# Experts of one turn laid between the attention steps of the next, in a four-turn gated cross-attention kernel

## The chip, the cores and the metric

The kernel runs on one core of a Trainium2 chip. Its engines are TensorE (PE, matmuls; its weight loads are shown as PEld), VectorE (DVE), ScalarE (ACT), GpSimd (POOL) and SyncE (SP), which issues the DMAs of the loop. The metric is the device time of one execution in microseconds, the median over runs.

## The reference

The input x is (8, 256, 128) in fp32, and so is the context. Four sublayers are added one after the other, each scaled by the tanh of a gate:

```python
x = x + jnp.tanh(g_xattn[0]) * _L0_xattn_ref(_layernorm(x, axis=-1), ctx_1024, ctx_1024, ...)
x = x + jnp.tanh(g_ffn[0]) * _L0_ffn_ref(_layernorm(x, axis=-1), ...)
x = x + jnp.tanh(g_xattn[1]) * _L1_xattn_ref(_layernorm(x, axis=-1), ctx_1024, ctx_1024, ...)
x = x + jnp.tanh(g_ffn[1]) * _L1_ffn_ref(_layernorm(x, axis=-1), ...)
```

The first is softmax attention with 16 heads of 8 (keys and values from the context). The second is two layers of local attention, 8 heads of 64 with a window of 64, each followed by a gated feed-forward. The third is a causal linear attention with 16 heads. The fourth is the mixture of experts, which the change is about: 32 experts with 64 hidden features, all of them computed for every token and weighted by a router that keeps 8, and a shared expert.

```python
aff = jax.nn.sigmoid(logits)
top_v, top_i = jax.lax.top_k(aff, K)
top_w = top_v / (jnp.sum(top_v, axis=-1, keepdims=True) + 1e-09)
w_full = w_full.at[jnp.arange(T)[:, None], top_i].set(top_w)
shared = jnp.dot(silu(jnp.dot(x, Wg_s) + bg_s) * (jnp.dot(x, Wu_s) + bu_s), Wd_s) + bd_s
gate = silu(jnp.einsum('th,ehi->eti', x, Wg) + bg[:, None, :])
up = jnp.einsum('th,ehi->eti', x, Wu) + bu[:, None, :]
down = jnp.einsum('eti,eih->eth', gate * up, Wd) + bd[:, None, :]
routed = jnp.einsum('te,eth->th', w_full, down)
```

## The kernel before

The batch of 8 is worked in four turns of two sequences, 512 tokens (four tiles of 128). Activations stand transposed, features on partitions and tokens along the free dimension. Each engine has a hardware loop over the four turns. At the end of a turn every engine drains, SP waits for all, clears the semaphores and opens the next turn, so nothing of a turn overlaps another but the load of the next inputs.

A turn goes: the front (transposes of inputs, layer norm, projections of keys, values and queries, which are split into bf16 parts and stacked); the first attention (matmuls of scores L662, maxima L1395 on VectorE, scores again less the maximum L689, exponential L1121, values L703); a round trip through DRAM that puts heads in order (order_dram, written at L459 and read at L462); the local layers, whose first matmul is the projection L758; the linear attention; the router, from the matmul of logits L993 and its exponential L1266 to the weights L1664; the experts; the last addition L1691, transposes L1051, copies L1283 and the store L470.

Experts are taken in 16 pairs, two experts filling 128 partitions, and a 17th step for the shared expert. A pair is four 512-column matmuls: gate L1007, up L1010, the weights L1014 (a bf16 selector matmul that spreads two rows of router weights, held as three bf16 parts in `wS`, over 64 partitions each) and down L1020, with L1022 for the shared one. ScalarE takes the silu of gate (L1279), VectorE multiplies it with up (L1677) and with the weights (L1684). PSUM banks 2/5 (gate), 3/6 (up) and 4/7 (weights) alternate, bank 0 collects down. The fp32 matmuls run in two passes each, so the profile shows two per program line and tile.

SP issues, in a turn: eight small DMAs `lq<-mxT` (maxima to rows of the query stack, in four groups of two), the two order round trips, the next loads, the store. `arena` in names of tiles is a shared pool of SBUF in which many tiles lie.

## Time and profile before

| | |
|---|---|
| median of the runs | 1327.37 us (1324.64 to 1338.22, 3 runs) |
| profiled execution | 1328.78 us, of which the span of the trace is 1326.7 us |
| TensorE clock granted, mean | 0.882 |
| PE / PEld busy | 1034.8 us (78%) / 627.6 us (47%) |
| DVE, ACT, POOL busy | 715.6 us (54%), 549.7 us (41%), 227.0 us (17%) |
| chain that ended last | PE 64%, DVE 21%, ACT 7%, issue 5%, DMA 2% |
| DMA | 15.87 MB, 12 GB/s in the mean |

Busy time is what an engine spent in instructions, as a share of the span. Rows of the timeline begin with start and duration in microseconds; engine, line, operation, and target<-source with shape and type follow, and in brackets the idle time of the engine before it and what released it. The granted clock is a share of TensorE's full speed (1.00 is 2.4 GHz, 0.50 is 1.2 GHz). A fused row with x2 covers both passes of a matmul.

### The profile page before, as it was taken

What the parts mean: (1) busy time and instruction counts of PE and PEld (TensorE: products, weight loads), DVE (VectorE), ACT (ScalarE), POOL (GpSimd) and SP (SyncE); (2) the same over time, 40 slices, a digit from 0 to 9 for tenths busy, and PEclk for the clock granted to TensorE, in tenths of its full rate; (3) what the DMA queues carried; (4) which work ended last, traced back from release to release, by engine and by line L of the source; (5) the groups of instructions that cost most, each with busy time, mean ns of one, the idle gap of its engine ahead of it and who ended that gap; (6) DMA issues with size and microseconds to landing.
All of it is one profiled execution on the core that took longest, in us unless ns stands there. A gap on an engine that the chain in (4) does not pass through costs nothing.

```text
span 1326.7 us, 17282 instructions
## 1 busy us (share of the span) xinstructions
PE 1034.8 (78%) x6580; PEld 627.6 (47%) x6580; DVE 715.6 (54%) x1512; ACT 549.7 (41%) x1062; POOL 227.0 (17%) x248
## 2 busy tenths in 40 slices
PE   4668888779766888878966688787895668887798
PEld 3335646534433564643443356464344335655443
DVE  4736374465474737455446373745555556474544
ACT  3454444422444454432245345443224633643332
POOL 4013040210101305030010230403001032131100
PEclk9678989979877998987966699898797869989979
DMA  8120000000001000000000100000000010000000
GB/s 239 40 33 1 1 0 1 1 0 1 11 3 33 1 1 0 1 0 0 1 11 3 32 1 1 0 1 0 0 1 11 8 28 1 1 1 1 0 0 9
DMA packets 51507, 15.87 MB, mean 12 GB/s; under 512 B 36109, under 2 KB 50128, under 8 KB 51408
## 3 DMA queue, kind: packets, MB, share of 16 engines
q1 hardware_dynamic: 50308, 14.42, 4.7%
q8 instruction: 58, 0.95, 0.3%
q14 instruction: 41, 0.34, 0.1%
q10 hardware_dynamic: 972, 0.16, 0.1%
q0 software_dynamic: 128, 0.01, 0.0%
HBM read 12.29 MB, written 2.10 MB: 11 GB/s over the span
## 4 chain that ended last, share of the span: by engine, by line
PE 64%; DVE 21%; ACT 7%; issue 5%; DMA 2%; ACTq 1%; PEldq 0%; SPq 0%; POOL 0%; DVEq 0%
PE bank L758 5%; PE bank L1007 5%; PE bank L1010 5%; PE bank L1020 4%; PE bank L850 4%; DVE mx L1395 3%; PE bank L810 3%; PE bank L836 3%; PE bank L921 3%; PE bank L582 3%; PE bank L881 2%; PE bank L851 2%; PE bank L662 2%; DVE mx L1492 2%; PE bank L703 2%
## 5 line engine op out<-in xcount | busy, mean ns | idle before, releaser
L528 POOL TENSOR_TENSOR arena<-arena,rot 128x256 f32<-128x256 f32 x64 | 51.3, 802 | 550.5 <-ACT arena L1160 550.5
L758 PE MATMUL bank<-w_qkv,hT 128*128 128x512 f32 x192 | 106.6, 702 | 26.3 <-DVE hT L1425 23.7
L1279 ACT ACTIVATE arena<-bank,vcol 128x512 f32<-128x512 f32 (+1 forms) x68 | 46.7, 687 | 143.5 <-PE bank L1007 143.4
L1677 DVE SCALAR_TENSOR_TENSOR arena<-bank,vcol,arena 128x512 f32<-128x512 f32 (+1 forms) x68 | 51.0, 750 | 82.6 <-PE bank L1010 73.6
L1395 DVE TENSOR_REDUCE mx<-bank 128x2 f32<-128x512 f32 x128 | 82.3, 686 | 22.9 <-PE bank L662 22.5
L1121 ACT ACTIVATE PT<-bank 128x512 f32<-128x512 f32 x128 | 70.8, 595 | 39.3 <-PE bank L689 38.6
L758 PEld LDWEIGHTS bank<-w_qkv,hT 128*128 128x128 f32 x192 | 41.3, 225 | 79.1 <-issue 59.1
L1160 ACT ACTIVATE arena<-bank 128x512 f32<-128x512 f32 x64 | 37.9, 593 | 98.2 <-PE bank L758 98.0
L1492 DVE TENSOR_REDUCE mx<-bank 128x2 f32<-128x384 f32 (+1 forms) x96 | 53.2, 597 | 44.8 <-PE bank L810 44.8
L1217 ACT ACTIVATE PT<-bank 128x320 f32<-128x320 f32 x128 | 48.8, 433 | 64.8 <-PE bank L836 64.8
L1007 PE MATMUL bank<-nT,w_g 128*128 128x512 f32 x128 | 71.5, 642 | 0.0
L850 PE MATMUL bank<-PT,lv 128*65 128x192 f32 x256 | 65.4, 337 | 5.5 <-ACT PT L1217 5.5
L1010 PE MATMUL bank<-nT,w_u 128*128 128x512 f32 x128 | 69.3, 624 | 0.0
L1363 DVE TENSOR_TENSOR arena<-arena,qk_in 128x512 f32<-128x512 f32 x64 | 49.9, 821 | 30.6 <-ACT qk_in L1147 30.6
L1505 DVE RECIPROCAL rsum<-bank 128x4 f32<-128x4 f32 x64 | 11.5, 180 | 99.6 <-PE bank L864 98.7
L1020 PE MATMUL bank<-arena,w_d 128*128 128x512 f32 x128 | 65.1, 594 | 0.0
L921 PE MATMUL bank<-nT,w 128*128 128x256 f32 (+1 forms) x192 | 49.3, 394 | 9.1 <-DVE nT L1543 9.1
L542 POOL TENSOR_TENSOR arena<-kv_c 128x1024 f32<-128x1024 f32 x16 | 31.1, 1975 | 147.7 <-PE bank L881 147.7
L703 PE MATMUL bank<-PT,arena 128*32 128x128 f32 x1024 | 47.3, 306 | 11.3 <-ACT oraw L1134 10.6
L790 PE MATMUL bank<-cf,arena 128*128 128x128 f32 x256 | 40.0, 296 | 20.2 <-DVE arena L1363 20.2
L530 POOL TENSOR_TENSOR arena<-arena,rot 128x256 f32<-128x256 f32 x64 | 55.6, 868 | 0.0
L810 PE MATMUL bank<-arena,lq 64*128 64x192 f32 (+1 forms) x512 | 53.7, 345 | 0.0
(224 smaller groups left out, 2176.4 us busy)
## 6 DMA issues: line engine op xcount, KB each, us to landing
w_qkv<-in_L_ffn_wqkv SPq DMA_DIRECT2D x2, 768.0 KB
x_tok<-in_x SPq DMA_DIRECT2D x5, 256.0 KB, 2.9
c_tok<-in_ctx SPq DMA_DIRECT2D x5, 256.0 KB, 3.2
order_dram<-att SPq DMA_DIRECT2D x16, 64.0 KB, 3.7
x_tok<-order_dram SPq DMA_DIRECT2D x8, 128.0 KB, 2.1
out<-o_out SPq DMA_DIRECT2D x4, 256.0 KB, 3.9
cb<-in_c_bf SPq DMA_DIRECT2D x1, 960.0 KB, 7.4
w<-in_L_ffn_w SPq DMA_DIRECT2D x2, 341.0 KB
```

Source lines behind the costliest of these rows:

```text
L530: nc.gpsimd.tensor_tensor(qk_s[:, m, :, h2:LD], qk[:, m, :, 0:h2], tab[:, :, h2:LD].to_broadcast([128, LH, h2]), ALU.mult)\
L703: last = mm(bank[7][32 * ps:32 * ps + VW, 128 * g:128 * g + 128], va[:, 8 * (TPB * (t // TPB) + kt) + 4 * g + ps, e, :], P[:, 128 * ps:128 ...
L758: mm(bank[proj[n % 6]][:, :], hT[:, :, :].rearrange("p b n -> p (b n)")[:, 128 * t:128 * t + 128], w_qkv[:, l, INNER * part:INNER * part + ...
L810: last = mm(o[e][:, w * j:w * j + w], lq[r, p0 + j, q0:q0 + 128], lkT[r, p0 + j, q0 - WIN * t:q0 + 128], start=False, stop=j == per - 1, s ...
L850: mm(o[:, 0:192], lv[:, TPB * bb, h, :], P[:, 0:192], start=True, stop=True)
L921: last = mm(bank[ffb[b][c]][0:w, N * half:N * half + N], w_1[:, l, at:at + w], nT[:, cols(b)], start=True, stop=True)
L1007: mm(bank[2 + 3 * (n % 2)][0:m, :], gw, nT[:, :], start=True, stop=True).then_inc(s_e_gate, 1)
L1010: mm(bank[3 + 3 * (n % 2)][0:m, :], uw, nT[:, :], start=True, stop=True).then_inc(s_e_up, 1)
L1020: mm(bank[0][:, :], w_d[:, n, :], hm[:, n % 2, :], start=False, stop=False).then_inc(s_e_down, 1)
L1121: A(PT[:, n % 4, :, :].rearrange("p a b -> p (a b)"), bank[4 + n % 3][:, :], ACT.Exp, scale=float(DH) ** -0.5).then_inc(s_a_exp, 1)
L1395: V.tensor_reduce(mx[:, t, 8 * e + 2 * pp:8 * e + 2 * pp + 2], bank[n % 3][:, :].rearrange("p (a k) -> p a k", a=2), AX_X, ALU.max).then_i ...
L1492: V.tensor_reduce(mx[:, TPB * bb + t, h0:min(h0 + 2 * per, H):2], bank[mring[n % 4]][:, 0:w * per].rearrange("p (h k) -> p h k", h=per), A ...
```

## The change

The loops are gone: every engine's program is written out for four turns, semaphores only count up (`of(s, n)` gives the value for a turn), and the drains, clears and the turn opening are dropped. `pair_turn(i)` returns the pieces of turn i, and the code beneath it calls them. `until(step)` turns the expert work into a counter: `fill(k)` runs half steps up to k of the 35. An even half step is a gate matmul (bank 2), an odd one the up matmul (bank 1) and the down matmul of the pair before (bank 0). In turns 1 to 3, the front runs the first two half steps of the turn before, `attention(before)` runs steps 2 to 8 among the score matmuls, one more per attention step s from 0 to 16 (9 to 25 in all), and the rest in one piece before `result_A(0)`. The last addition, transposes, copies and store of turn i stand behind that. The last turn's 35 half steps run alone at the end.

The transposes of the next turn's inputs, its centring, variance and normalisation activations move into the tail of `linear`; `xT` is doubled. The first attention has fewer banks: 3 and 4 for scores, 5 and 6 for scores less maximum, where each had a ring of three.

The weights' matmul is gone, with the selector constants (960 KB of constants become 448 KB) and the split of the weights. The weights, times 0.5, are written to `w_dram` (32 x 512, 64 KB) and read back pair by pair into four buffers `wb`, each read a broadcast of 2 rows over 128 partitions (256 KB). The read for pair n+4 waits until pair n's gate has been weighted. Silu becomes tanh: with z = gate + bias, silu(z)·w is (tanh(z/2) + 1)·z·(w/2), in three VectorE operations where there were two. The core of the diff, with SP first, then the attention steps and the experts on TensorE, ScalarE and VectorE:

```diff
+                def weights_written():
+
+                    sp.wait_ge(s_weights_out, of(s_weights_out, 2))
+                    sp.dma_start(w_dram[:, :], wH[:, :]).then_inc(s_w_written, 16)
+                    sp.wait_ge(s_w_written, of(s_w_written, 16))
+
+                def weights_spread(n):
+
+                    if n >= WB:
+                        sp.wait_ge(s_e_gate_weighted, of(s_e_gate_weighted, n - WB + 1))
+                    sp.dma_start(wb[:, n % WB, :], w_dram[2 * n:2 * n + 2, :].unsqueeze(1).to_broadcast([2, I, TOK]))\
+                      .then_inc(s_w_spread[n % WB], 16)
...
+            turns = [pair_turn(i) for i in range(TURNS)]
+            for i in range(TURNS):
+                for t in range(T):
+                    turns[i]["max_rows"](t)
+                    if i > 0:
+                        for n in ((4, 5, 6), (7, 8), (9, 10), (11, 12))[t]:
+                            turns[i - 1]["weights_spread"](n)
+                turns[i]["order_heads"](0)
+                if i > 0:
+                    for n in (13, 14, 15):
+                        turns[i - 1]["weights_spread"](n)
+                turns[i]["order_heads"](1)
+                if i > 0:
+                    turns[i - 1]["store"]()
+                if i + 1 < TURNS:
+                    turns[i]["load_next"]()
+                turns[i]["weights_written"]()
+                for n in range(WB):
+                    turns[i]["weights_spread"](n)
+            for n in range(WB, PAIRS):
+                turns[TURNS - 1]["weights_spread"](n)
+            turns[TURNS - 1]["store"]()
+            sp.wait_ge(s_stored, 16 * TURNS)
...
+                    experts(8)
+                    for s in range(PAIRS_A + 1):
+                        if s < PAIRS_A:
+                            score_A(s)
+                        experts(9 + s)
+                        if s < PAIRS_A - 8:
...
-                    if n <= PAIRS:
-                        gate_up(n)
-                        if n < PAIRS:
-                            weights(n)
-                    if n == 2:
-                        down(0)
-                    down(n - 1)
...
+                    if k % 2 == 0 and n <= PAIRS:
+                        w = w_g[:, 2 * n:2 * n + 2, :].rearrange("p e i -> p (e i)") if n < PAIRS else w_gs[:, 0, :]
+                        if n >= 1:
+                            pe.wait_ge(s_e_tanh, of(s_e_tanh, n))
+                            pe.wait_ge(s_e_gate_weighted, of(s_e_gate_weighted, n))
+                        else:
+                            pe.wait_ge(s_normal, of(s_normal, 6 * NB))
+                        mm(bank[2][0:m, :], w, nT[:, :], start=True, stop=True).then_inc(s_e_gate, 1)
+                    if k % 2 and n <= PAIRS:
+                        w = w_u[:, 2 * n:2 * n + 2, :].rearrange("p e i -> p (e i)") if n < PAIRS else w_gs[:, 1, :]
+                        if n >= 1:
+                            pe.wait_ge(s_e_hidden, of(s_e_hidden, n))
+                        else:
+                            pe.wait_ge(s_logits_exp, of(s_logits_exp, 1))
+                        mm(bank[1][0:m, :], w, nT[:, :], start=True, stop=True).then_inc(s_e_up, 1)
+                    if k % 2 and n >= 1:
+                        mm(bank[0][:, :], w_d[:, n - 1, :], hm[:, (n - 1) % 2, :], start=False, stop=False).then_inc(s_e_down, 1)
+                    if k == STEPS - 1:
+                        pe.wait_ge(s_e_hidden, of(s_e_hidden, PAIRS + 1))
+                        mm(bank[0][:, :], w_ds[:, :], hm[0:I, PAIRS % 2, :], start=False, stop=True).then_inc(s_e_down, 1)
...
+                        A(th[0:m, n % 2, :], bank[2][0:m, :], ACT.Tanh, bias=vhalf[0:m, v:v + 1], scale=0.5)\
+                            .then_inc(s_e_tanh, 1)
...
+                            dve.wait_ge(s_w_spread[n % WB], of(s_w_spread[n % WB], 16 * (n // WB + 1)))
+                            V.scalar_tensor_tensor(out=gw[:, n % 2, :], in0=bank[2][:, :], scalar=vcol[:, v:v + 1],
+                                                   in1=wb[:, n % WB, :], op0=ALU.add, op1=ALU.mult).then_inc(s_e_gate_weighted, 1)
+                        else:
+                            V.tensor_scalar(gw[0:m, n % 2, :], bank[2][0:m, :], vcol[0:m, v:v + 1], 0.5,
+                                            ALU.add, ALU.mult).then_inc(s_e_gate_weighted, 1)
+                    if k % 2 and n <= PAIRS:
+                        v = V_BU + n if n < PAIRS else V_BUS
+                        dve.wait_ge(s_e_gate_weighted, of(s_e_gate_weighted, n + 1))
+                        V.scalar_tensor_tensor(out=gw[0:m, n % 2, :], in0=th[0:m, n % 2, :], scalar=1.0,
+                                               in1=gw[0:m, n % 2, :], op0=ALU.add, op1=ALU.mult).then_inc(s_e_silu, 1)
+                        dve.wait_ge(s_e_silu, of(s_e_silu, n + 1))
+                        dve.wait_ge(s_e_up, of(s_e_up, n + 1))
+                        if n >= 2:
+                            dve.wait_ge(s_e_down, of(s_e_down, n - 1))
+                        V.scalar_tensor_tensor(out=hm[0:m, n % 2, :], in0=bank[1][0:m, :], scalar=vcol[0:m, v:v + 1],
+                                               in1=gw[0:m, n % 2, :], op0=ALU.add, op1=ALU.mult).then_inc(s_e_hidden, 1)
```

On SP, a turn's row of DMAs was this in the loop (`lq<-mxT` are the maxima, `order_dram` the round trips):

```order
L452 DMA lq<-mxT 3x8x128 x8
L459 DMA order_dram<-att 128x16x8 x2
L462 DMA x_tok<-order_dram 128x2x128
L459 DMA order_dram<-att 128x16x8 x2
L462 DMA x_tok<-order_dram 128x2x128
```

From the weights of one turn to the first round trip of the next it is now (`w_dram` and `wb` are the weights' way to DRAM and back):

```order
L487 DMA w_dram<-arena 32x512
L494 DMA wb<-w_dram 128x1x512 x4
L459 DMA lq<-mxT 3x8x128 x2
L494 DMA wb<-w_dram 128x1x512 x3
L459 DMA lq<-mxT 3x8x128 x2
L494 DMA wb<-w_dram 128x1x512 x2
L459 DMA lq<-mxT 3x8x128 x2
L494 DMA wb<-w_dram 128x1x512 x2
L459 DMA lq<-mxT 3x8x128 x2
L494 DMA wb<-w_dram 128x1x512 x2
L466 DMA order_dram<-att 128x16x8 x2
L469 DMA x_tok<-order_dram 128x2x128
```

Behind it stand the last three spreads, then the second round trip. The maxima and the first round trip now queue behind spreads that wait for a free buffer.

On VectorE the first attention was reductions in groups of eight, each followed by a split of the maxima:

```order
L1395 TENSOR_REDUCE mx<-bank 128x2 x8
L1336 CAST mx_p<-mx 128x2x8
L1338 TENSOR_TENSOR mx_r<-mx,mx_p 128x16
L1340 CAST mx_p<-mx_r 128x2x8
L1342 TENSOR_TENSOR mx_p<-mx_r,mx_p 128x2x8
L1395 TENSOR_REDUCE mx<-bank 128x2 x8
```

Now the experts of the turn before stand between them. L1908 weights the gate (it reads `wb`), L1916 and L1922 are the silu and the product with up, L1589 the reductions:

```order
L1908 SCALAR_TENSOR_TENSOR arena<-bank,vcol,wb 128x512
L1589 TENSOR_REDUCE mx<-bank 128x2 x2
L1916 SCALAR_TENSOR_TENSOR arena<-arena 128x512
L1922 SCALAR_TENSOR_TENSOR arena<-bank,vcol,arena 128x512
L1589 TENSOR_REDUCE mx<-bank 128x2 x2
```

So a reduction stands behind a weighting that needs its spread. On TensorE the steps of the first attention were scores less maximum (L689), scores (L662), values (L703):

```order
L689 MATMUL bank<-lq,arena 128x128 x8
L662 MATMUL bank<-arena,lq 128x256 x4
L703 MATMUL bank<-PT,arena 32x128 x8
L689 MATMUL bank<-lq,arena 128x128 x8
L662 MATMUL bank<-arena,lq 128x256 x4
```

Now each step also holds half a pair (gate L1105; up L1112 with the down L1114 of the pair before):

```order
L750 MATMUL bank<-lq,arena 128x128 x8
L1105 MATMUL bank<-nT,w_g 128x512
L722 MATMUL bank<-arena,lq 128x256 x4
L765 MATMUL bank<-PT,arena 32x128 x8
L750 MATMUL bank<-lq,arena 128x128 x8
L1112 MATMUL bank<-nT,w_u 128x512
L1114 MATMUL bank<-arena,w_d 128x512
L722 MATMUL bank<-arena,lq 128x256 x4
```

## Rows read from the trace of the kernel before

**Rows 1.** Windows: us; PE, PEld, DVE, ACT, POOL busy; PEclk; DMA share; GB/s

```profile
364.70:404.20 39.50, 26.05 (x457) 13.94 (x456) 24.84 (x53) 21.14 (x43) 0.00 (x0) 0.77 0.06 6
412.60:579.00 166.40, 135.43 (x849) 91.37 (x850) 93.95 (x188) 78.68 (x159) 44.39 (x44) 0.92 0.02 5
690.30:729.80 39.50, 26.80 (x399) 14.85 (x401) 24.84 (x53) 19.47 (x38) 0.00 (x0) 0.66 0.01 3
666.00:690.30 24.30, 16.15 (x114) 13.86 (x115) 10.39 (x37) 12.69 (x19) 4.25 (x5) 0.72 0.06 14
```

**Rows 2.** Timeline of one expert pair, all engines

```profile
626.02 1.02 PE L1007 MATMUL bank<-nT,w_g 128*128 128x512 f32 x2
...
626.88 1.02 PE L1010 MATMUL bank<-nT,w_u 128*128 128x512 f32 x2
...
627.08 0.69 ACT L1279 ACTIVATE arena<-bank,vcol 128x512 f32<-128x512 f32 x1 [2.11 <-PE bank L1007]
...
627.74 0.38 PE L1014 MATMUL bank<-wS,cb 96*128 96x512 bf16 x1
...
627.99 0.75 DVE L1677 SCALAR_TENSOR_TENSOR arena<-bank,vcol,arena 128x512 f32<-128x512 f32 x1 [1.32 <-PE bank L1010]
...
628.82 1.02 PE L1007 MATMUL bank<-nT,w_g 128*128 128x512 f32 x2
```

**Rows 3.** Timeline: logits' exponential, the next turn's first projection, the last down matmul

```profile
285.41 0.28 ACT L1266 ACTIVATE arena<-bank 128x128 f32<-128x128 f32 x1 [1.61 <-PE bank L993]
...
412.68 1.19 PE L758 MATMUL bank<-w_qkv,hT 128*128 128x512 f32 x1 [2.10 <-DVE hT L1425]
...
611.32 0.28 ACT L1266 ACTIVATE arena<-bank 128x128 f32<-128x128 f32 x1 [1.18 <-PE bank L993]
...
742.17 1.19 PE L758 MATMUL bank<-w_qkv,hT 128*128 128x512 f32 x1 [2.10 <-DVE hT L1425]
...
942.32 0.28 ACT L1266 ACTIVATE arena<-bank 128x128 f32<-128x128 f32 x1 [1.18 <-PE bank L993]
...
1068.64 1.19 PE L758 MATMUL bank<-w_qkv,hT 128*128 128x512 f32 x1 [2.09 <-DVE hT L1425]
...
1268.50 0.28 ACT L1266 ACTIVATE arena<-bank 128x128 f32<-128x128 f32 x1 [1.61 <-PE bank L993]
...
1320.81 1.12 PE L1022 MATMUL bank<-arena,w_ds 64*128 64x512 f32 x2
```

**Rows 4.** DMA packets of 372:377 (maxima) and 404:408 (order read), with issues

```profile
q1 hardware_dynamic: 54, 0.01, 1.1%
...
lq<-mxT SPq DMA_DIRECT2D x2, 6.0 KB
...
q1 hardware_dynamic: 272, 0.13, 11.0%
...
x_tok<-order_dram SPq DMA_DIRECT2D x1, 128.0 KB, 2.0
```

**Rows 5.** Windows (columns as in rows 1), where DMAs run at their highest rates

```profile
15.00:16.00 1.00, 0.00 (x0) 0.00 (x0) 0.96 (x3) 0.00 (x0) 1.00 (x3) 1.00 0.96 392
422.00:424.00 2.00, 1.33 (x4) 0.53 (x4) 0.56 (x1) 0.86 (x4) 0.06 (x1) 1.00 0.84 251
```

**Rows 6.** Groups by line, ScalarE: count, busy us, mean ns, idle before

```profile
L1093 ACT ACTIVATE cT<-bank 128x512 f32<-128x512 f32 x4 | 2.4, 597 | 4.6 <-PE bank L598 4.6
L1078 ACT ACTIVATE ln_sq<-bank 128x256 f32<-128x256 f32 x48 | 18.0, 384 | 64.1 <-PE bank L582 62.9
```

**Rows 7.** Timeline of turn 1: router weights ready, their transposes copied

```profile
614.71 0.29 DVE L1664 TENSOR_TENSOR arena<-arena,tinv 128x128 f32<-128x128 f32 x1
...
617.25 0.57 ACT L1273 ACTIVATE wT<-bank 32x512 f32<-32x512 f32 x1
```

**Rows 8.** Chain that ended last, turn 2: the order round trip

```profile
729.47 4.25 DMA order_dram<-att
...
733.73 2.11 DMA x_tok<-order_dram
```

More of the change, by code:

```diff
@@ L676, in score_A @@
+                    max_transposed(t, range(t, t + 1), 7)
                 def score_A(s):
@@ new lines, in _ @@
+            turns = [pair_turn(i) for i in range(TURNS)]
+            turns[0]["inputs_turned"]()
+            turns[0]["centre_inputs"]()
+            turns[0]["var_inputs"]()
+            for i in range(TURNS):
+                before = turns[i - 1] if i else None
+                turns[i]["front"](before)
+                turns[i]["attention"](before)
+                turns[i]["local"](before)
+                turns[i]["linear"](turns[i + 1] if i + 1 < TURNS else None)
+            last = turns[TURNS - 1]
@@ L1056, in _ @@
+            last["fill"](2)
+            last["weights_turned"]()
+            last["bias_started"]()
+            last["fill"](STEPS)
+            last["final_turned"]()
         @block.scalar
@@ new lines, in pair_turn @@
+                return dict(inputs_copied=inputs_copied, norm_inputs=norm_inputs, front=front, attention=attention,
+                            local=local, linear=linear, fill=until(step), weights_copied=weights_copied,
+                            final_stored=final_stored)
+            turns = [pair_turn(i) for i in range(TURNS)]
+            act.preload_act_table_set("natural_log_exp_and_others")
+            turns[0]["inputs_copied"]()
+            turns[0]["norm_inputs"]()
+            act.preload_act_table_set("exp_and_others")
@@ L1287, in _ @@
+            for i in range(TURNS):
+                before = turns[i - 1] if i else None
+                turns[i]["front"](before)
+                turns[i]["attention"](before)
+                turns[i]["local"]()
+                turns[i]["linear"](turns[i + 1] if i + 1 < TURNS else None)
+            last = turns[TURNS - 1]
+            last["fill"](2)
+            last["weights_copied"]()
+            last["fill"](STEPS)
+            last["final_stored"]()
         @block.vector
@@ L1698 @@
+            turns = [pair_turn(i) for i in range(TURNS)]
+            turns[0]["inputs_streamed"]()
+            for i in range(TURNS):
+                before = turns[i - 1] if i else None
+                turns[i]["front"](before)
+                turns[i]["attention"](before)
+                turns[i]["local"]()
+                turns[i]["linear"](turns[i + 1] if i + 1 < TURNS else None)
+            last = turns[TURNS - 1]
+            last["fill"](STEPS)
+            last["final"]()
 _OUT = ((B, N, D), "float32")
```

1993 lines of the change are left out of this document (1031 added, 962 removed).

## The prediction

> **What bounds the kernel now.** I read the windows first, by stage, because the change lays one stage over another. In the first attention of turns 1 and 2 no engine is full: TensorE has 26 of 39.5 us, VectorE 24.8, ScalarE about 20, and the granted clock is 0.77 and 0.66; in the local layers TensorE has 135 of 166 us at 0.92 [rows 1]. Then the timeline of the experts. There a pair begins every 2.80 us (626.02 to 628.82). TensorE never waits: gate, up and down, about 0.86 each (626.02 to 626.88, the second half of a 1.02 row is hidden), and 0.22 to 0.38 for the weights' matmul L1014, while VectorE has 0.75 and 0.69, ScalarE 0.69 [rows 2]. So the stages are complementary: attention waits on links between engines, the experts are TensorE bound. Last, the anchors: from the exponential of the router logits (L1266) to the next turn's first local projection (L758) takes 127.3, 130.9 and 126.3 us, 384.4 in three turns, 29% of the span; that stretch holds everything the change overlaps. In the last turn nothing follows, and 52.8 us after its exponential the last down matmul L1022 starts, 53.4 with its 1.12 [rows 3].
>
> **The new resource.** The change overlaps engines' work, but it also swaps the weights' matmul (hidden in TensorE's queue, 0.38) for a DMA per pair: 2 rows of 2 KB spread over 128 partitions, 256 KB, sixteen a turn, 64 in all. The trace has no such transfer. What it has is how transfers split. Two 3-row DMAs (lq<-mxT) made 54 packets, 2 x (24 + 3); the 128-row read of order_dram, 256 rows of 512 bytes, made 272, 256 + 16 [rows 4]. I read the extra packets as one for each DMA engine used: 3 for an outer size of 3, 16 for 128. The source of a spread has an outer size of 2 (two experts), and 2 is all it shares with the 128 partitions of its target. So I take two engines, 131,072 bytes on each. This speaks against the change. The Trainium skill, page DMA: Bandwidth & Descriptors, section "Why a DMA increments its semaphore by 16 and not by 1", states that the number of engines is the largest count up to 16 that divides the slowest dimension of both sides; the trace agrees, with 3 for the 3-row transfers, and by that rule the sum is the forecast below, without it rival 1.
>
> Rate of one engine, from two windows: the loads at 15:16 moved 392 GB/s at a share of 0.96 of 16, 25.5 GB/s each, and the 512 byte rows at 422:424 251 GB/s at 0.84, 18.7 each [rows 5]. A spread takes 131,072/25.5 = 5.1 us by the one and 7.0 by the other. Its rows are 2 KB, nearer to the long loads: 24 GB/s, **5.5 us a spread**. Both ends stay for the range. Four buffers let four wait in line, so landings come every 5.5 us, whatever the engines could do. A pair in the sum thus costs 5.5 us where it cost 2.8, though beside 39.5 us of attention.
>
> **The change part by part** (turn 1; the others alike).
> (a) The next turn's centring, squares and normalisation stand in the tail of linear, some ahead of the logits. On ScalarE the cT copy 0.60, two squares of 0.38 and four normalisation activations of the same size [rows 6] come to 2.9; with 0.3 of links and variance matmul, the exponential moves from 611.3 to 614.6. The same work is gone from the front, so the stretch pays only this 3.3 once.
> (b) Weights: before, they are ready at 614.71 + 0.29, 3.7 after the exponential [rows 7]; now at 618.3. Four transposes 0.7, two copies at up to 0.57 [rows 7] put together with links at 1.1: 620.1. The write of 64 KB to DRAM: above a 128 KB read (2.11) it lies at 2.1, a scattered write of two 64 KB took 4.25 [rows 8]; I take 2.6, near the compact one: 622.7. The read back: a 128 KB one has 2.11 of which 0.5 is bytes (131,072/251 GB/s), so 1.6 of latency [rows 5, 8], and 5.5: **the first spread lands at 629.8**, 15.2 after the exponential. That is not VectorE's bound: its front (splits of K and q; 10.39 us busy from 666.0 to 690.3 [rows 1]) fills the same time and is done near 630.
> (c) Spreads 1 to 12 land 5.5 apart: the twelfth at 695.8. Attention itself, 39.5 us plus interleaved work, does not last so long, and waits: a DVE row that lacks its spread stands in order before the reductions that attention needs. The two order round trips share SP and these engines: order_heads(0) stands behind spreads 10 to 12 and holds 13 to 15 behind its wait. Its write lands about 1 after the twelfth (696.8); the read's issue 0.5, then latency 1.6 and 5.5 put spread 13 at 704.5 (8.7 later, not 5.5), and spread 15 at 715.5.
> (d) After the last spread: gate's weighting 0.75, shared gate matmul 1.02, tanh 0.69, three DVE operations at 0.75, down 1.02 [rows 2], 5.7 with 0.4 of links: 721.6. (e) Final, order and the layer norm until the first projection: before, from the last landing at 735.84 (733.73 + 2.11) to 742.17, 6.3 [rows 3, 8]; with 0.4 for the last of final, 6.7: 728.3.
> The stretch from 611.3 is 117.0 where the mean before is 128.1: −11.1, three times: **−33**.
> (f) The last turn's pairs have no attention beside them. First spread 15.2 after 1268.5 (here (a) costs nothing, the front nothing): 1283.7; the fifteenth, all in a row, 82.5 later, 1366.2; (d) 6.1: 1372.3, where before it was 1321.9 [rows 3]: **+50.4**.
> Costed at nothing: the turn boundary's drains and clears (their time is in the stretch before, between last down and first transpose; they vanish inside it), the fewer constants (loaded while the first matmuls' weights load), more DVE operations (three of 0.75 instead of 0.75 and 0.69: 0.8 more a pair), and single buffered gate and up banks. All three are covered by the 5.5 us pace; without this cover they are priced in rival 1.
> Sum: −33 + 50.4 = +17.4 on the profiled span 1326.7: 1344.1; with its own 2.1 outside the span 1346.2. That execution, 1328.78, lies 1.4 above the median of the runs shown: **1345 us**. One us of spread is worth 64 us in all; I use total = 1345 + 64 x (R − 5.5), and 1327 is met at R = 5.2.
>
> **Rival 1, sixteen engines (or different pairs of engines at a time).** Then a spread is 262,144/392 GB/s = 0.7 us of bytes [rows 5] and hidden, and the change does what its interleaving suggests. The loop from the first reduction to the last down has at least TensorE's 26.05 + 16 x 2.56 = 67 us [rows 1, 2], at most 39.5 + 50 = 89.5 without any overlap; waits in attention are two thirds filled by half pairs, so 80. A turn: 3.3 (a), 17.5 of front and router, 80, 6.9 of end: 107.7 for 128.1, −20.4, three times −61. In the last turn the single banks chain gate 1.02, tanh 0.69, three DVE 0.75: two pairs in 6.0, 3.0 a pair for 2.8; starting at 1279.3 it ends at 1330.2, +8.3. Net −53: 1327.4 − 54 = **1273**. For it: nothing in the trace is a broadcast from 2 rows. Against it: the packet counts [rows 4].
> **Rival 2, a slower pace.** Two engines at 512-byte rate, 7.0 us: 1345 + 96 = **1441**; R 6.2 gives 1390. The broadcast reads one 2 KB row 64 times, and order's transfers share the queue. Also here: TensorE, sparsely fed while it waits for spreads, keeps the clock of 0.66 to 0.77 [rows 1] (half speed parts of the time), by which the pairs of the last turn at 2 x 2.56 = 5.1 are still just under the pace: the clock alone decides only from R below 5.1.
> **Rival 3, the pace at its best.** R = 5.1, or spreads that start a little earlier: 1345 − 26 = **1319 to 1322**, no measurable change or just faster. For it the 25.5 GB/s were read at 15:16 with longer rows; against it, no room for the gap between two transfers.
>
> **How the numbers follow.** About 1% is what a measurement can tell from no change, below 1314 and above 1341. Forecast (two engines, R 5.2 to 5.9, 1325 to 1370) 0.55; rival 1 0.18; rival 2 0.17; rival 3 0.10. Slower: forecast 0.35 (R above 5.44), rival 2 0.15. Same: forecast 0.17, rival 3 0.06, rival 2 0.02. Faster: rival 1 0.18, rival 3 0.04, forecast 0.03 (an overlap better than taken in (c)). Range: to 1270 it takes in rival 1's own value, to 1390 R = 6.2; what lies beyond is under 0.2. As both signs hold much, the forecast's own range is 1320 to 1370.
>
> **What would show it.** Right: the spreads (wb<-w_dram) have 128 + 2 packets and land 5.5 us apart; the weighting on VectorE waits on DMA wb, with the most idle time of any group; the last turn takes 104 us from logits exponential to last down, for 53; the stretch to the first projection is 117 for 128. Step (b) is wrong if the first landing is not 15 us after the exponential, (c) if order_heads(0) costs nothing between spreads 12 and 13. Spreads with 128 + 16 packets, no idle on wb and pairs of 3.0 us in the last turn mean rival 1. Spreads of 6.5 or more mean rival 2, and so would a clock near 0.5 in the loop. The prediction fails above all if the engine count is misread: it carries 72 us between forecast and rival 1.

## The result and the profile after

| | |
|---|---|
| median of the runs | 1380.93 us (1379.51 to 1382.46, 4 runs) |
| before, beside it | 1327.09 us (1324.64 to 1338.22, 4 runs) |
| ratio | 1.039, interval 1.033 to 1.045 |
| span of the profiled execution | 1380.4 us, before 1326.7 |

The kernel became slower by 54 us; the forecast was 18. The sign held, and the wide range to 1390; the size did not. It was three times too small, and 1381 lies outside the forecast's own range of 1320 to 1370.

The page of the changed kernel, its busy times, its chain by engine, its group of the weighting on VectorE, and its order write among the DMA issues:

```profile
PE 1064.6 (77%) x6500; PEld 621.7 (45%) x6500; DVE 763.8 (55%) x1569; ACT 545.2 (39%) x1060; POOL 226.1 (16%) x248
...
PE 55%; DVE 22%; DMA 11%; ACT 7%; issue 4%; ACTq 0%; SPq 0%; POOL 0%; DVEq 0%
...
L1908 DVE SCALAR_TENSOR_TENSOR arena<-bank,vcol,wb 128x512 f32<-128x512 f32 x64 | 47.8, 746 | 146.0 <-DMA wb<-w_dram 85.4
...
order_dram<-att SPq DMA_DIRECT2D x16, 64.0 KB, 11.4
```

DMA rose from 2% to 11% of the chain, nearly all of it the spreads. The weighting L1908 is what waits: 146 us of idle time before it, 85.4 of them for a spread. (It is not the largest idle time of any group, as the prediction's sign had it: ScalarE's tanh L1431 has 163.8.) The order write takes 11.4 us to land where it took 3.7.

The anchors answer to [rows 3], in the same order (L1419 is the logits' exponential, L842 the projection, L1117 the last down matmul):

```profile
290.90 0.28 ACT L1419 ACTIVATE arena<-bank 128x128 f32<-128x128 f32 x1
...
417.31 1.19 PE L842 MATMUL bank<-w_qkv,hT 128*128 128x512 f32 x1 [1.24 <-DVE hT L1615]
...
619.77 0.28 ACT L1419 ACTIVATE arena<-bank 128x128 f32<-128x128 f32 x1
...
745.01 0.67 PE L842 MATMUL bank<-w_qkv,hT 128*128 128x512 f32 x1 [1.66 <-DVE hT L1615]
...
947.43 0.28 ACT L1419 ACTIVATE arena<-bank 128x128 f32<-128x128 f32 x1
...
1074.62 1.19 PE L842 MATMUL bank<-w_qkv,hT 128*128 128x512 f32 x1 [1.24 <-DVE hT L1615]
...
1275.33 0.28 ACT L1419 ACTIVATE arena<-bank 128x128 f32<-128x128 f32 x1 [1.18 <-PE bank L1091]
...
1374.66 1.18 PE L1117 MATMUL bank<-arena,w_ds 64*128 64x512 f32 x2
```

From them the 53.7 us of span fall into four parts. Exponential to projection, called the stretch below: 126.4, 125.2 and 127.2, where it was 127.3, 130.9 and 126.3; together −5.6. Projection to the next exponential: 10.6 more in four turns, 9.8 of it in the three with a tail for the next turn. The last turn, from exponential to the start of the last down matmul: 99.3 for 52.3, +47.0. The start, up to the first projection: 87.4 for 85.6, +1.8. So the overlap of three turns gained nothing (they cost 4.2 with the tails), and the uncovered last turn cost 47.

In the last turn the cause stands in the timeline of VectorE, its first two weightings:

```profile
1290.52 0.75 DVE L1908 SCALAR_TENSOR_TENSOR arena<-bank,vcol,wb 128x512 f32<-128x512 f32 x1 [11.51 <-DMA wb<-w_dram]
1295.73 0.75 DVE L1908 SCALAR_TENSOR_TENSOR arena<-bank,vcol,wb 128x512 f32<-128x512 f32 x1 [2.95 <-DMA wb<-w_dram]
```

The first comes 15.2 us after the exponential, and then all sixteen stand 5.19 to 5.23 apart, each behind the first with about 2.95 of waiting for its spread. The DMA view of 1310 to 1350 shows how it is carried:

```profile
q1 hardware_dynamic: 997, 2.01, 13.1%
```

40 us at 5.22 a spread are 7.66 spreads; 997 packets are 130 each, 128 rows and 2. The share of 13.1% is 2.1 of 16 engines. They move 50 GB/s: 131,072 bytes on each of two in 5.22 us are 25.1 GB/s each, nearly the rate of the long loads in [rows 5] (25.5). By the rule of the Trainium skill that the prediction cited (page DMA: Bandwidth & Descriptors, section "Why a DMA increments its semaphore by 16 and not by 1") the engines are the largest count up to 16 that divides the slowest dimension of both sides, here two; the trace agrees, with 2 packets beyond the 128.

In turns 1 to 3 the picture is another. VectorE's weightings in turn 1, numbers 0, 1, 2 and then 12 to 15:

```profile
642.68 0.65 DVE L1908 SCALAR_TENSOR_TENSOR arena<-bank,vcol,wb 128x512 f32<-128x512 f32 x1
...
652.27 0.75 DVE L1908 SCALAR_TENSOR_TENSOR arena<-bank,vcol,wb 128x512 f32<-128x512 f32 x1 [4.13 <-PE bank L1105]
...
663.34 0.75 DVE L1908 SCALAR_TENSOR_TENSOR arena<-bank,vcol,wb 128x512 f32<-128x512 f32 x1 [1.06 <-PE bank L1105]
...
716.60 0.75 DVE L1908 SCALAR_TENSOR_TENSOR arena<-bank,vcol,wb 128x512 f32<-128x512 f32 x1 [2.20 <-ACT arena L1431]
...
722.96 0.75 DVE L1908 SCALAR_TENSOR_TENSOR arena<-bank,vcol,wb 128x512 f32<-128x512 f32 x1 [3.23 <-DMA wb<-w_dram]
728.16 0.75 DVE L1908 SCALAR_TENSOR_TENSOR arena<-bank,vcol,wb 128x512 f32<-128x512 f32 x1 [2.94 <-DMA wb<-w_dram]
733.50 0.75 DVE L1908 SCALAR_TENSOR_TENSOR arena<-bank,vcol,wb 128x512 f32<-128x512 f32 x1 [3.08 <-DMA wb<-w_dram]
```

The first stands 22.9 us after the exponential, not 15.2, and has no idle time on a spread. Up to number 12 no row waits for one; where there is idle time, it is mostly for the gate matmul or the tanh. Only the last three wait for DMA. SP's issue of spreads 11 and 12, and two pieces of the chain that ended last, show why these three are late:

```profile
698.90 1.11 SPq L494 DMA_DIRECT2D wb<-w_dram  x2
...
703.86 10.81 DMA order_dram<-att
...
716.20 17.18 DMA wb<-w_dram
```

The order write is issued 4.5 us behind spreads 11 and 12 and lands after 10.8 us, about what these two take at 5.2 each; with sixteen engines it takes 3.7 (below). SP waits for it before it issues spreads 13 to 15, which then come 5.2 to 5.3 apart. What held the first weighting is in the waits of VectorE from 619.8 to 643 (us in total, times, longest):

```profile
DVE arena L1523 <- PE bank L702: 7.7, 1, 7.7
```

L702 is the q projection of the next turn's attention. TensorE has it behind the transposes of the key stacks (L678) and the bias matmul (L1133):

```profile
631.47 1.95 PE L678 MATMUL bank<-cb,arena 128*128 128x128 bf16 x16 [0.26 <-ACT arena L1233]
633.35 2.07 PE L1133 MATMUL bank<-wT,b_d 32*128 32x512 f32 x2
635.35 2.08 PE L702 MATMUL bank<-w_a,arena 128*128 128x128 f32 x8
```

And between 643 and 703 TensorE is nearly full (53.25 of 60 us), where before attention alone had 26 of 39.5 [rows 1]:

```profile
643.00:703.00 60.00, 53.25 (x413) 24.53 (x414) 42.94 (x80) 23.98 (x44) 1.50 (x1) 0.88 0.11 41
```

### The profile page after: what moved, and what is told of

Its sections match the earlier page's. It is cut to its first block, busy times and chain, and to the rows that moved or that the text cites. A ratio compares the mean times of both kernels' runs of the same rounds, so it can differ in the third digit from the quotient of the medians.

```text
span 1380.4 us, 17182 instructions
## 1 busy us (share of the span) xinstructions
PE 1064.6 (77%) x6500; PEld 621.7 (45%) x6500; DVE 763.8 (55%) x1569; ACT 545.2 (39%) x1060; POOL 226.1 (16%) x248
## 4 chain that ended last, share of the span: by engine, by line
PE 55%; DVE 22%; DMA 11%; ACT 7%; issue 4%; ACTq 0%; SPq 0%; POOL 0%; DVEq 0%
DMA wb<-w_dram 10%; PE bank L842 5%; PE bank L940 4%; PE bank L900 3%; PE bank L1011 3%; PE bank L926 3%; PE bank L1105 3%; PE bank L1112 3%; PE bank L630 2%; PE bank L971 2%; PE bank L1114 2%; PE bank L765 2%; PE bank L722 2%; PE bank L941 2%; DVE mx L1718 2%
## 5 line engine op out<-in xcount | busy, mean ns | idle before, releaser
L572 POOL TENSOR_TENSOR arena<-arena,rot 128x256 f32<-128x256 f32 x64 | 50.8, 794 | 640.2 <-ACT arena L1306 640.1
L1908 DVE SCALAR_TENSOR_TENSOR arena<-bank,vcol,wb 128x512 f32<-128x512 f32 x64 | 47.8, 746 | 146.0 <-DMA wb<-w_dram 85.4
L842 PE MATMUL bank<-w_qkv,hT 128*128 128x512 f32 x192 | 103.9, 687 | 23.5 <-DVE hT L1615 20.8
L1431 ACT ACTIVATE arena<-bank,vhalf 128x512 f32<-128x512 f32 (+1 forms) x68 | 46.7, 686 | 163.8 <-PE bank L1105 163.8
L1105 PE MATMUL bank<-nT,w_g 128*128 128x512 f32 x128 | 75.2, 671 | 38.2 <-DVE arena L1908 38.2
L1589 DVE TENSOR_REDUCE mx<-bank 128x2 f32<-128x512 f32 x128 | 81.9, 684 | 13.3 <-PE bank L722 13.3
L1112 PE MATMUL bank<-nT,w_u 128*128 128x512 f32 x128 | 78.7, 701 | 6.0 <-DVE arena L1922 6.0
L1114 PE MATMUL bank<-arena,w_d 128*128 128x512 f32 x128 | 73.8, 662 | 0.0
L842 PEld LDWEIGHTS bank<-w_qkv,hT 128*128 128x128 f32 x192 | 40.2, 219 | 73.7 <-issue 54.1
L1731 DVE RECIPROCAL rsum<-bank 128x4 f32<-128x4 f32 x64 | 11.5, 180 | 99.9 <-PE bank L954 99.1
L722 PE MATMUL bank<-arena,lq 64*128 64x256 bf16 x256 | 40.3, 309 | 19.9 <-DVE mx L1589 18.8
L1922 DVE SCALAR_TENSOR_TENSOR arena<-bank,vcol,arena 128x512 f32<-128x512 f32 (+1 forms) x68 | 51.0, 751 | 6.6 <-PE bank L1112 4.3
## 6 DMA issues: line engine op xcount, KB each, us to landing
order_dram<-att SPq DMA_DIRECT2D x16, 64.0 KB, 11.4
```

Source lines behind the costliest of these rows:

```text
L722: last = mm(bank[3 + e][:, 256 * ps:256 * ps + 256], qS[r, p, 128 * t:128 * t + 128], kS[r, p, N * (t // TPB):N * (t // TPB) + N], start=p ...
L842: mm(bank[proj[n % 6]][:, :], hT[:, :, :].rearrange("p b n -> p (b n)")[:, 128 * t:128 * t + 128], w_qkv[:, l, INNER * part:INNER * part + ...
L1105: mm(bank[2][0:m, :], w, nT[:, :], start=True, stop=True).then_inc(s_e_gate, 1)
L1112: mm(bank[1][0:m, :], w, nT[:, :], start=True, stop=True).then_inc(s_e_up, 1)
L1114: mm(bank[0][:, :], w_d[:, n - 1, :], hm[:, (n - 1) % 2, :], start=False, stop=False).then_inc(s_e_down, 1)
L1589: V.tensor_reduce(mx[:, t, 8 * e + 2 * pp:8 * e + 2 * pp + 2], bank[3 + e][:, :].rearrange("p (a k) -> p a k", a=2), AX_X, ALU.max).then_i ...
```

## Experiments

The theory after this trace: two engines pace the uncovered last turn, and in the interleaved turns they only delay the last three pairs; the rest of a turn's stretch is set by TensorE's work and the order of the front. Its rival is the prediction's own picture, in which spreads pace the whole loop.

**Sixteen engines (a_sixteen).** Each spread becomes two DMAs whose source and target begin with a dimension of 64 (semaphore values doubled to match).

```diff
-                    sp.dma_start(wb[:, n % WB, :], w_dram[2 * n:2 * n + 2, :].unsqueeze(1).to_broadcast([2, I, TOK]))\
-                      .then_inc(s_w_spread[n % WB], 16)
+                    for e in range(2):
+                        sp.dma_start(wb[I * e:I * e + I, n % WB, :], w_dram[2 * n + e:2 * n + e + 1, :].to_broadcast([I, TOK]))\
+                          .then_inc(s_w_spread[n % WB], 16)
```

> Each spread is issued as two DMAs, one per expert, whose source and target both have an outer size of 64; same bytes, same waits. Theory (two engines pace only what has no other bound): the changed kernel's pairs of the last turn came 5.22 us apart behind the DMA and would come about 3.4 apart by its single banks, -29, and the first one 4.5 earlier; in turns 1 to 3 the attention steps are bound by TensorE and only the last three pairs waited for spreads (9.3 us of waits) with an order write of 10.8 us ahead: -8 to -10 a turn. In all 1381 - 60 = 1321 us (1313 to 1332). Rival 1 (the DMA pace governs the whole interleaved loop, as the prediction had it): 1275 to 1290. Rival 2 (the bytes cost what they cost, on however many engines): 1370 or more.

Measured: 1320.59 us, ratio to before 0.994 (0.992 to 0.996), 60 less than the changed kernel. The order write is back at its old time, and a spread, now two DMAs of 128 KB, lands in 3.0 us (issues on the page):

```profile
wb<-w_dram SPq DMA_DIRECT2D x128, 128.0 KB, 3.0
order_dram<-att SPq DMA_DIRECT2D x16, 64.0 KB, 3.7
```

The DMA view of 1262 to 1300, in the last turn, has 13.1 spreads (3.43 MB) in 2100 packets. That is 160 each, twice 64 rows and 16, where it was 128 and 2. By the prediction's own reading of such packets [rows 4] the spreads now run on sixteen engines:

```profile
q1 hardware_dynamic: 2100, 3.43, 29.7%
```

Its anchors in turn 1 and the last turn (L1420 exponential, L843 projection, L1118 last down):

```profile
610.76 0.28 ACT L1420 ACTIVATE arena<-bank 128x128 f32<-128x128 f32 x1
...
729.55 1.19 PE L843 MATMUL bank<-w_qkv,hT 128*128 128x512 f32 x1 [1.38 <-DVE hT L1616]
...
1249.32 0.28 ACT L1420 ACTIVATE arena<-bank 128x128 f32<-128x128 f32 x1 [1.18 <-PE bank L1092]
...
1312.78 1.12 PE L1118 MATMUL bank<-arena,w_ds 64*128 64x512 f32 x2 [1.17 <-DVE arena L1923]
```

The interleaved stretch is 118.8 for 125.2, the last turn 63.5 for 99.3. In the interleaved turns the first weighting stands at 22.9 again and the intervals from weighting to weighting up to number 12 are the same to 0.1 (9.6, 11.1, 5.9, 4.6, 5.2, 5.9, 6.1, 5.6, 5.4, 5.4, 4.8, 4.5 in turn 1; only the fourth of the first stretch differs, 4.6 for 3.0), while the last three fell from 6.4, 5.2 and 5.3 to 4.3, 2.8 and 3.2. So the two-engine pace was not what set the first twelve intervals. In the last turn pairs alternate 2.8 and 3.2. Rival 1 of the prediction (1273) falls as well: with sixteen engines the change brings 0.6%, not 4%.

**The last turn alone (i_last_sixteen).** The changed kernel with that edit in the last turn only.

```diff
+                    if i == TURNS - 1:
+                        for e in range(2):
+                            sp.dma_start(wb[I * e:I * e + I, n % WB, :], w_dram[2 * n + e:2 * n + e + 1, :].to_broadcast([I, TOK]))\
+                              .then_inc(s_w_spread[n % WB], 16)
+                    else:
...
-                            dve.wait_ge(s_w_spread[n % WB], of(s_w_spread[n % WB], 16 * (n // WB + 1)))
+                            dve.wait_ge(s_w_spread[n % WB], of(s_w_spread[n % WB], (32 if i == TURNS - 1 else 16) * (n // WB + 1)))
```

> The changed kernel, where only the last turn's spreads are issued as two DMAs on one expert each (outer size 64); turns 1 to 3 keep the one DMA with an outer size of 2. It splits what a_sixteen gave (60 us) between the uncovered last turn and the interleaved ones. Theory: the last turn's stretch from exponential to last down goes from 99.3 to 63.5 as in a_sixteen, 36 us: about 1345; the other 24 are the last three pairs of each interleaved turn. Rival (the two-engine spreads of turn 3's interleaving also shift work into the last turn, or the three turns hold most of it): above 1355.

Measured: 1345.16 us, 1.013 (1.010 to 1.017). Of the 60 us that two engines cost, 36 lie in the last turn and 24 in the three interleaved ones.

**Two banks in the last turn (b_last_double).** On top of sixteen engines.

```diff
+                    two = 1 if i == TURNS - 1 else 0
+                    gb, ub = ((2, 4)[n % 2], (1, 3)[n % 2]) if two else (2, 1)
...
-                        if n >= 1:
-                            pe.wait_ge(s_e_tanh, of(s_e_tanh, n))
-                            pe.wait_ge(s_e_gate_weighted, of(s_e_gate_weighted, n))
+                        if n > two:
+                            pe.wait_ge(s_e_tanh, of(s_e_tanh, n - two))
+                            pe.wait_ge(s_e_gate_weighted, of(s_e_gate_weighted, n - two))
```

> a_sixteen, and in the last turn gate and up matmuls alternate between two banks each (2/4, 1/3), as the kernel before did. Theory (the single banks chain gate, tanh and the three VectorE operations at about 3.4 us a pair, TensorE alone needs 2.6 to 2.8): 16 pairs by 0.6 to 0.7, 10 us less than a_sixteen, about 1311. Rival (TensorE or the landings bound the last turn already): no difference over 3 us.

Measured: 1313.99 us, 0.988 (0.985 to 0.990), 6.6 less. Pairs come 2.57 apart, as in these rows of VectorE:

```profile
1280.80 0.75 DVE L1917 SCALAR_TENSOR_TENSOR arena<-bank,vcol,wb 128x512 f32<-128x512 f32 x1 [0.31 <-ACT arena L1438]
1283.37 0.75 DVE L1917 SCALAR_TENSOR_TENSOR arena<-bank,vcol,wb 128x512 f32<-128x512 f32 x1 [0.31 <-ACT arena L1438]
```

The theory held, its 3.4 us for single banks was too much (3.0 by the measurement, as the prediction had it). The pair without the weights' matmul is 0.23 shorter than in [rows 2], yet the last turn still takes 56.3 against 52.3. Of these 4.0, the first weighting has 2.9: with the way over DRAM it stands 11.0 us after the exponential, where in the kernel before it stood at 8.1 (1276.62).

**Two banks for the pairs behind attention too (e_end_double).**

```diff
-                    two = 1 if i == TURNS - 1 else 0
-                    gb, ub = ((2, 4)[n % 2], (1, 3)[n % 2]) if two else (2, 1)
+                    two = 1 if i == TURNS - 1 or n >= 13 else 0
+                    gb, ub = ((2, 5)[n % 2], (1, 6)[n % 2]) if two else (2, 1)
```

> b_last_double, and in turns 1 to 3 the pairs from 13 on, which run when no attention step is left, alternate banks as well (2/5, 1/6). Theory: 4 pairs a turn by 0.6 to 0.8, 3 us a turn, about 1302, 9 less than b_last_double. Rival: these pairs are bound by the end of attention or by spreads, no difference over 2 us.

Measured: 1313.43 us, the same as b_last_double. The last intervals did fall (2.6 and 2.6 for 2.8 and 3.2), and the stretch stayed at 118.8. Where the gain went is in the chain that ended last. First e_end_double, the centring and the variance matmul behind the last addition:

```profile
724.73 1.24 PE bank L631 x2
...
726.42 1.23 PE bank L635 x2
```

Then a_sixteen, whose interleaved turns have the pace of b_last_double:

```profile
725.59 0.71 PE bank L631 x2
...
726.76 0.71 PE bank L635 x2
```

The windows 724 to 728 of both (e_end_double first) show the granted clock, 0.53 and 0.93:

```profile
724.00:728.00 4.00, 2.80 (x7) 1.79 (x8) 0.68 (x2) 0.70 (x2) 0.00 (x0) 0.53 0.00 0
```

```profile
724.00:728.00 4.00, 2.53 (x11) 1.41 (x10) 1.26 (x3) 0.86 (x3) 0.00 (x0) 0.93 0.00 0
```

Measured from its exponential, the centring starts 1.05 us earlier in e_end_double (113.8 for 114.8), and then the two matmuls take 1.05 more. The clock fell to its lower level between 724 and 725, in a_sixteen between 727 and 728; TensorE's dense work before it had ended at 721 and 722. Neither theory nor rival had that, and why the clock fell 3 us earlier for pairs that ended 1 us earlier was not tried.

**No interleaving (c_whole).** Sixteen engines, all half steps ahead of the next attention, on all engines and with the spreads on SP ahead of the maxima.

```diff
                     def experts(k):
                         if before:
                             before["fill"](k)
 
+                    experts(STEPS)
...
-                for n in range(WB):
+                for n in range(PAIRS):
                     turns[i]["weights_spread"](n)
```

> a_sixteen without interleaving: all 35 half steps of a turn run ahead of the next turn's first attention, and all 16 spreads are issued ahead of its maxima. What differs from a_sixteen is what laying half pairs between attention steps brings. Theory (attention leaves TensorE about 13 of 39.5 us and the single banks leave it idle between pairs, so both fill each other): 16 pairs by 3.4 and 39.5 of attention behind them, 94 against about 83, +10 a turn, 1350. Rival (the interleaved loop is as slow as its parts in a row): within 6 us of a_sixteen.

Measured: 1341.2 us, 1.009 (1.006 to 1.012), 20.6 more than a_sixteen: stretches of 125.9 against 118.8. The laying of half pairs between attention steps brings 7 us a turn, where the theory had 10.

**The q projection first (f_q_first).** On b_last_double, TensorE does the q projection ahead of the key stacks' transposes.

```diff
+                    pe.wait_ge(s_normal, of(s_normal, NB))
+                    for t in range(T):
+                        last = mm(bank[3][:, 128 * t:128 * t + 128], nT0[:, 128 * t:128 * t + 128], w_a[:, 0, :],
+                                  start=True, stop=True)
+                    last.then_inc(s_projected, 1)
                     pe.wait_ge(s_padded, of(s_padded, 2))
...
-                    pe.wait_ge(s_normal, of(s_normal, NB))
-                    for t in range(T):
-                        last = mm(bank[3][:, 128 * t:128 * t + 128], nT0[:, 128 * t:128 * t + 128], w_a[:, 0, :],
-                                  start=True, stop=True)
-                    last.then_inc(s_projected, 1)
```

> b_last_double, and in the front TensorE does the first attention's q projection (four tiles, 2.08 us) ahead of the transposes of the key stacks and the bias matmul, instead of behind them. In b_last_double VectorE stood idle 7.7 us there for the projection, between the splits of K and of q, and the first weighting came 22.9 us after the logits' exponential where the prediction had 15.2. Theory (the first weighting is late by this order on TensorE, not by its spread): it moves to 17 to 18.5, 4 to 5 us a turn, 12 to 15 in all, about 1301. Rival 1 (the key stacks, now later, hold the first scores instead): less than 3 us in all. Rival 2 (the spread's landing is next in line, at 16): gains end at 22.9 - 16.

Measured: 1303.31 us, 0.981 (0.978 to 0.984), 10.7 less. VectorE's wait for this projection (waits, 607.7 to 630) fell from 7.7:

```profile
DVE arena L1530 <- PE bank L694: 2.2, 1, 2.2
DVE arena L1551 <- PE bank L679: 1.9, 1, 1.9
```

The first weighting stands at 19.3 and the stretch is 113.6, 5.2 less. Between projection and exponential 0.8 to 1.8 us a turn were lost, 6.1 in four turns, which these runs do not explain. So the order of the front, not the spread, held the first weighting; it came back by 3.6, with 1.9 of a new wait for transposes behind it.

**The exponential first (g_exp_first).** On b_last_double, logits' matmuls and exponential ahead of the next turn's normalisation.

```diff
-                    if after:
-                        after["norm_inputs"]()
                     act.wait_ge(s_logits, of(s_logits, 1))
                     A(flat(r_e), bank[1][:, 0:T * E], ACT.Exp, scale=-1.0).then_inc(s_logits_exp, 1)
+                    if after:
+                        after["norm_inputs"]()
```

> b_last_double, and in the tail of linear the exponential of the logits runs ahead of the next turn's squares and normalisation (ScalarE) and the logits' matmuls ahead of its variance matmuls (TensorE). Theory: the exponential is 2 to 3 us earlier in turns 0 to 2, but the front behind it is bound by VectorE's router chain and then the q projection, so most of it comes through: -4 to -7 in all, about 1308. Rival (ScalarE's normalisation is now late for the front and its table load moves onto the path): no gain, or up to 3 us slower.

Measured: 1304.08 us, 0.982 (0.979 to 0.985), 9.9 less where 4 to 7 were expected, and not where they were expected. From projection to exponential a turn takes as long as in b_last_double (202.3 for 202.0 in turn 1); the stretch went from 118.8 to 115. In it VectorE's wait for the q projection fell from 7.7 to 5.5, and its first operation behind the exponential takes 0.23 us where b_last_double has 1.70, beside a memset on GpSimd:

```profile
611.69 1.81 POOL L559 MEMSET arena<- 128x2048 f32 x1
...
611.87 1.70 DVE L1884 TENSOR_SCALAR arena<-arena 128x128 f32<-128x128 f32 x1 [2.51 <-ACT arena L1424]
```

With the exponential first, the operation stands ahead of that memset (607.45 and 608.82). The changed kernel has the same 1.70 in its three stretches. The two together are 3.7 of the 3.9. That the memset is what held the operation was not tried. So this gain too lies in the front, and is no price of step (a) of the prediction. Both in one (h_both):

> f_q_first and g_exp_first in one. Theory: both shorten the same stretch one behind the other and add up, about 1296. Rival: the q projection, moved ahead, needs the normalised inputs that g_exp_first makes later, so that it gains no more than f_q_first.

Measured: 1296.01 us, 0.976 (0.973 to 0.979), the fastest of all; 18.0 less than b_last_double where the two alone gave 20.6. Stretches of 112 to 114.6, first weighting at 17.2 (18.3 once).

**Less work on TensorE, less on VectorE.** On h_both, columns left out of one operation (j_small_down), then of the other (k_small_silu), then of both (l_both_small).

```diff
-                        mm(bank[0][:, :], w_d[:, n - 1, :], hm[:, (n - 1) % 2, :], start=False, stop=False).then_inc(s_e_down, 1)
+                        mm(bank[0][:, 0:64], w_d[:, n - 1, :], hm[:, (n - 1) % 2, 0:64], start=False, stop=False).then_inc(s_e_down, 1)
```

> h_both, but the down matmul of the 16 pairs takes 64 of the 512 columns, so the experts' result is left out for the other columns; every wait and instruction count stays. Takes about 0.75 us of TensorE from each pair. Theory (the interleaved loop is bound by TensorE's own work): 14 pairs a turn by 0.7, 10 us in each of three turns, and the last turn falls from 2.6 to VectorE's 2.2 a pair, 6: 1296 - 36 = 1260 (1250 to 1270). Rival (the loop is bound by links or by VectorE): less than 12 us, nearly all of it in the last turn.

Measured: 1276.37 us, 19.6 less than h_both, about half of what was expected. The three stretches fell by 9.0 and the last turn by 5.9; another 5.9 lie between projection and exponential, where the edit changes nothing. That part moves by up to 2 us a turn from kernel to kernel without an edit in it (in the last turn 198.8 in a_sixteen, 200.8 in i_last_sixteen), so a few us of a total are not the edit's. 0.69 of TensorE's time (0.86 to 0.17 in the chain) left each pair, and the intervals from weighting 5 to 13 fell by 0.2 to 0.7 (5.9, 6.1, 5.6, 5.4, 5.4, 4.8, 4.5, 4.3 to 5.4, 5.6, 5.4, 4.7, 4.7, 4.1, 3.8, 3.7). The first four did not fall (9.7, 11.1, 5.9, 3.0 to 9.7, 11.4, 6.9, 2.9). TensorE paces the later part of the loop and not its beginning.

```diff
-                        V.scalar_tensor_tensor(out=gw[0:m, n % 2, :], in0=th[0:m, n % 2, :], scalar=1.0,
-                                               in1=gw[0:m, n % 2, :], op0=ALU.add, op1=ALU.mult).then_inc(s_e_silu, 1)
+                        V.scalar_tensor_tensor(out=gw[0:m, n % 2, 0:64], in0=th[0:m, n % 2, 0:64], scalar=1.0,
+                                               in1=gw[0:m, n % 2, 0:64], op0=ALU.add, op1=ALU.mult).then_inc(s_e_silu, 1)
```

> h_both, but the VectorE operation (tanh + 1) x weighted gate takes 64 of the 512 columns, so the silu is left out for the other columns; waits and counts stay. Takes about 0.55 us of VectorE from each pair. Theory (TensorE bound): the loop and the last turn keep their pace, within 5 us of 1296. Rival (VectorE, which has one operation more a pair than before, bounds the loop): 8 us a turn, 1272 or less.

Measured: 1290.13 us, 5.9 less. The last turn gave 2.6 and the three stretches nothing (339.3 in all for 339.0); 5.3 lie again between projection and exponential. That operation takes 221 ns in the mean, for 688 in h_both. The third operation on VectorE is hidden in the interleaved loop.

> h_both with both edits: the down matmul of the 16 pairs and VectorE's (tanh + 1) x weighted gate take 64 of 512 columns (the experts' result is wrong for the rest). j_small_down gave 19.6 us where 36 were expected, 5.8 of it in the last turn: weighting intervals of pairs 5 to 13 fell by 0.5 to 0.7, the others did not. Theory A (the rest of the interleaved stretch is paced by a chain through both engines and ScalarE, of which each edit alone frees nothing): the interleaved stretches fall by 3 us a turn or more against j_small_down, and the last turn by 6: 1262 or less. Theory B (the rest is waits of the attention's maxima and its own projections at the lower clock, which neither edit touches): only the last turn gains, 16 pairs by about 0.4: 1268 to 1272.

Measured: 1272.9 us, 3.5 less than j_small_down. The total is next to B's value (1268 to 1272), but its parts are not B's. The three stretches fell by 1.8 each and the last turn by 3.3, 8.7 in all, where A had 15 or more and B nothing in the stretches and 6 in the last turn; 5.3 were lost again between projection and exponential. So neither theory is shown: a chain through both engines holds a part of the loop, less than A had. The first two intervals, 9.7 and about 11.4, remain in all of these interleaved kernels. They hold the first maxima and two projections for the third sublayer; that these are the cause was not tried.

No run keeps the weights' matmul, none gives the first attention its larger rings of banks back, and none puts the drains back. So what each of these parts of the change brings or costs by itself in the interleaved turns stays open.

## Why the prediction was wrong in size

The sum was right about the resource. Its error lay in two steps: in (b), which let VectorE's front be done when the first spread lands, and in (c), which let the spreads pace the loop.

- **Two engines**: right. 128 + 2 packets, 2.1 engines of 16.
- **5.5 us a spread**: mis-sized, 5.22. This is nearly the rate of the long loads, 25.1 GB/s an engine (25.5 in [rows 5]) for a guess of 24. With 5.22 the prediction's own formula gives 1345 − 18 = 1327, no change at all. The measured 54 us therefore do not come from a slower pace; rival 2, a slower pace, is out, though its 1390 was nearer.
- **(a) the tail, +3.3**: 3.7, 3.8 and 2.3 in the three turns, right in size. That this work has to stand ahead of the exponential was not the cost: with the exponential first (g_exp_first) the part from projection to exponential stayed as long.
- **(b) the first spread at 15.2 after the exponential**: right to 0.1 in the last turn (1275.33 to 1290.52), in part by luck: the write took 1.6 us for 2.6, and the steps around it 1.1 more. "It is done near 630", 15.4 after the exponential, is the step that failed. VectorE's front was done 22.9 us after it, since its q split waited 7.7 us for a projection that TensorE had behind other work. VectorE's busy time of the front (10.39 us [rows 1]) was counted, its wait was not. The first weighting is late by 7.7 us a turn, 23 in all; the two changes of order together (h_both) bring it to 17.2 and take 5.7 of it back.
- **(c) the spreads pace the loop at 5.5**: failed too. The first twelve intervals add up to 73.9 us for 66, with no wait for a spread, and they are the same with sixteen engines. For the later ones TensorE's own work sets the pace (j_small_down); what sets the first ones is open. The delay of spread 13 behind the order round trip was rightly seen; together the path from first to last weighting took 90.8 for 85.7, 5 a turn, 15 in all.
- **(d), (e) the end, 12.8**: 12.6, 11.5 and 13.0 from the last weighting to the projection.
- **(f) the last turn, +50.4**: +47.0, right within the error of the pace.
- **Costed at nothing**: 1.8 us before the first projection, and 0.8 in the last turn's path to its exponential, were not nothing. The single banks were indeed covered by the spreads in the last turn, and once the cover is gone a pair takes 3.0 there, as written.
- **Two slips that carry nothing**: the last down matmul before starts 52.3 us after its exponential, not 52.8 (the 53.4 with its 1.12 is right), and rival 1's net of −53 makes 1274, not 1273.

Three turns should have gained 33 and cost 4 instead: 37.5 of the miss. The last turn gave 3.4 back, and 2.6 came at the start and in the last turn's way to its exponential. Together that is 36.7, for the 36.3 by which the span missed its 1344.1.

Rival 1 was wrong in part for the same reason as (b): with the DMA hidden the kernel takes 1321, not 1273. In a_sixteen the first reduction comes 25.6 us after the exponential (636.37), not 17.5, and the loop from there to the end of the last down took 87.9 where 80 was taken, and 80 was already a number between bounds.

## What to carry to other kernels

When two stages are laid over each other, their summed busy time is not enough to price it; the order in which each in-order engine meets the other stage's work counts as well. Write down what every engine waits for in the first microseconds of the overlap, since moving one projection ahead gave 10.7 us here. A stage that loses its partner in the last turn keeps every cost that the overlap hides elsewhere (47 of 54 us), so it wants its own form, here two banks and fast spreads. And look at the first dimension of a DMA that replicates a few rows: the same bytes in two DMAs of 64 rows, for one with 2, took 60 us off the kernel. The Trainium skill states it as a rule, page DMA: Bandwidth & Descriptors, section "Rules for kernel authors": "Put a dim whose size is a multiple of 16 (ideally the 128 partitions) outermost"; a_sixteen agrees, with 1380.9 to 1320.6 us.

## What the runs showed that was not expected

A small transfer behind large ones on two engines can be as late as they are: the order write of 64 KB took 10.8 us to land behind two spreads, and 3.7 when these ran on sixteen engines with the same bytes. And 1.05 us won ahead of a short chain of dependent matmuls was lost again in it, as the granted clock there was 0.53 for 0.93.
